# Self-attention: the transposes of the normalised rows behind the second head's transposes, their scaling on ACT behind its rounding

**Trace summary.** One profiled execution on the slowest core, in us unless ns is written; L12 is line 12 of the kernel. 1 busy time (PEld: TensorE's weight loads), 2 busy tenths in 40 slices (PEclk: granted clock), 3 DMA queues, 4 the chain that ended last, 5 costly groups with the idle time before them and its releaser, 6 DMA issues.

```text
span 3187.6 us, 80333 instructions
## 1 busy us (share of the span) xinstructions
PE 3066.3 (96%) x25636; PEld 2896.4 (91%) x25636; DVE 2413.0 (76%) x5818; ACT 2489.9 (78%) x8185; POOL 2211.0 (69%) x2692
## 2 busy tenths in 40 slices
PE   7999999999999999999999999999999999999998
PEld 6888899998898899999888989999888899999886
DVE  6888888845888888864788878873778788883577
ACT  6787788967777888976778778886777878896655
POOL 6777767777777667777776766777776676778411
PEclk9999999999999999999999999999999999999999
DMA  2000011101000001101100001110100001111200
GB/s 100 21 7 13 7 25 37 32 24 39 21 13 7 13 17 38 32 24 33 34 7 13 7 17 30 39 24 27 40 14 7 13 14 27 32 37 41 68 14 14
DMA packets 94390, 81.15 MB, mean 25 GB/s; under 512 B 76720, under 2 KB 80816, under 8 KB 94128
## 3 DMA queue, kind: packets, MB, share of 16 engines
q1 hardware_dynamic: 92400, 76.23, 8.6%
q10 hardware_dynamic: 1728, 1.61, 0.2%
HBM read 55.26 MB, written 2.10 MB: 18 GB/s over the span
## 4 chain that ended last, share of the span: by engine, by line
PE 69%; ACT 11%; issue 8%; DVE 7%; POOL 4%; DMA 1%; ACTq 0%; POOLq 0%; SPq 0%; DVEq 0%
PE sc L571 7%; PE pj L264 6%; PE pt L554 5%; PE pj L265 5%; PE pj L266 4%; PE pv L264 3%; PE po L264 3%; PE pv L266 3%; PE pv L265 3%; PE pt L960 3%; PE po L265 3%; PE po L266 3%; PE pv L544 3%; PE sc L266 3%; PE sc L264 3%
## 5 line engine op out<-in xcount | busy, mean ns | idle before, releaser
L809 POOL TENSOR_TENSOR prob<-prob,rsum 128x512 f32<-128x512 f32 x512 | 536.0, 1047 | 377.2 <-DVE rsum L717 377.0
L651 ACT ACTIVATE prob<-sc,nmax 128x256 f32<-128x256 f32 x1024 | 478.1, 477 | 213.4 <-DVE nmax L712 213.2
L721 DVE TENSOR_TENSOR ptl<-pt,pth 128x512 fp32r<-128x512 f32 x512 | 352.4, 688 | 136.1 <-ACT pth L637 127.9
L798 POOL TENSOR_TENSOR otl<-otr,oth 128x256 fp32r<-128x256 f32 x512 | 378.8, 740 | 40.2
L712 DVE TENSOR_REDUCE nmax<-sc 128x2 f32<-128x512 f32 x512 | 350.9, 686 | 53.2 <-PE sc L571 46.0
L793 POOL TENSOR_TENSOR oth<-otr,ones 128x256 fp32r<-128x256 f32 x512 | 342.7, 669 | 56.3 <-DVE otr L731 48.5
L637 ACT ACTIVATE pth<-pt 128x512 fp32r<-128x512 f32 x512 | 306.9, 599 | 83.3 <-PE pt L554 75.5
L1044 ACT ACTIVATE prob<-sc,nmax 128x77 f32<-128x77 f32 x1024 | 319.1, 324 | 17.6 <-DVE nmax L1095 10.2
L544 PE MATMUL pv<-pth,vhl 128*128 128x256 f32 x1024 | 301.8, 317 | 21.3 <-DVE otr L731 14.1
L264 PE MATMUL pj<-hTh,w0h 128*128 128x256 f32 x1024 | 315.9, 309 | 6.1 <-DVE hTl L371 3.2
L554 PE MATMUL pt<-ident,prob 128*128 128x128 f32 x2048 | 311.1, 275 | 3.8 <-POOL prob L809 2.7
(11 more groups left out here) (300 smaller groups left out, 12165.2 us busy)
## 6 DMA issues: line engine op xcount, KB each, us to landing
staged<-in_wts SPq DMA_DIRECT2D x82, 512.0 KB, 3.6
kbk<-w0h SPq DMA_DIRECT2D x192, 39.0 KB, 2.0
kbk<-w0l SPq DMA_DIRECT2D x192, 39.0 KB, 2.0
landed<-in_wts SPq DMA_DIRECT2D x13, 512.0 KB, 5.9
kbk<-w1h SPq DMA_DIRECT2D x64, 39.0 KB, 2.0
kbk<-w1l SPq DMA_DIRECT2D x64, 39.0 KB, 2.0
out_y<-otr SPq DMA_DIRECT2D x8, 256.0 KB, 2.1
xres<-in_x SPq DMA_DIRECT2D x1, 1536.0 KB, 9.2
```

What stands on the lines that cost most here:

```text
L651: last = act.activation(prob[:, j, q * S:(q + 1) * S], sc[j][:, q * S:(q + 1) * S], ACT.Exp, bias=nmax[:, j, q:q + 1], accum_out=psums[:, ...
L721: dve.tensor_tensor(ptl[:, j, :], pt[j][:, :], f(pth[:, j, :]), ALU.subtract).then_inc(a_pl, 1)
L798: pool.tensor_tensor(otl[:, m, :], otr[:, m, :], f(oth[:, m, :]), ALU.subtract)\
L809: pool.tensor_tensor(v, v, rsum[:, j, 0:2].unsqueeze(2).to_broadcast([P, 2, S]), ALU.mult).then_inc(a_nm, 1)
```

**Timings so far.**

| | before |
|---|---|
| median of 3 runs | 3187.15 us (3187.11 to 3190.31) |
| profiled execution: its time, and its span | 3189.41 us, 3187.6 us |
| PE busy | 3066.3 us (96%) |
| PE weight loads busy | 2896.4 us (91%) |
| ACT busy | 2489.9 us (78%) |
| DVE busy | 2413.0 us (76%) |
| POOL busy | 2211.0 us (69%) |
| chain that ended last | PE 69%, ACT 11%, issue 8%, DVE 7%, POOL 4%, DMA 1% |

**Computes.**

```python
for i in range(4):
    h = _ln(x, ln1_g[i], ln1_b[i])
    qkv = h @ w_qkv[i]
    q, k, v = jnp.split(qkv, 3, axis=-1)      # 16 heads of 64, 256 tokens, batch of 8
    x = _mha(_heads(q), _heads(k), _heads(v)) @ w_sa_o[i] + b_sa_o[i] + x
    h = _ln(x, ln2_g[i], ln2_b[i])            # cross-attention, then feed-forward
    ...
```

**Patch.** In slot 4 PE issues the four transposes of the normalised rows behind `turn(1)`, and so behind the 12 matmuls of the next pair's projection too, and no longer ahead of that projection. ACT issues their scaling behind `hi(1)`, no longer ahead of it. Every instruction stays what it was; only the order on two engines differs, in one slot of eight.

```diff
--- before.py
+++ after.py
@@ -574,8 +574,6 @@
                                 last.then_inc(a_sc, 1)
             if c1:
                 c_slot_pe(pe, c1, 2, "tail")
-            if new and s == A_LN:
-                ln_turn(pe, a.vuses + A_LN_USE, a.lns + 1, vb, v_full, v_free)
             if mode == "last" and s == 7:
                 b_qk_pe(pe, 0, a.uses + NPAIR, a.lns + 2, 1)
             elif new:
@@ -589,6 +587,9 @@
                 b_qk_pe(pe, 1, b0.uses + 1, b0.lns + 1, 2)
             if at(1):
                 turn(1)
+            if new and s == A_LN:
+                ln_turn(pe, a.vuses + A_LN_USE, a.lns + 1, vb, v_full, v_free)
+            if at(1):
                 out_of(1, 0)
             if at(2):
                 p = (s - 2) % NPAIR
@@ -661,10 +662,11 @@
             if mode == "first" and s == 2:
                 act.wait_ge(par_in, a.l * 32 + 32)
                 act.wait_ge(pn_in, a.l * 16 + 16)
+            if at(1):
+                hi(1)
             if new and s == A_LN:
                 ln_raw_act(act, 1 if mode == "last" else 0, a.vuses + A_LN_USE)
             if at(1):
-                hi(1)
                 halves_meet(1, 0)
             if mode == "first":
                 for i in LOW_HI[a.l > 0].get(s, ()):
```

**Effect.** About level: a run takes 0.38% more time than it did.

The changed kernel takes 3200.77 us (median of 6 runs, 3198.2 to 3201.72) against 3187.6 us (6 runs, 3187.11 to 3190.31): ratio 1.0038, 95% interval 1.0025 to 1.0051. It is 13.2 us slower, 0.41 us for each of the 32 slots that the change touches.

What follows compares the result with a forecast made beforehand. ACT, not PE, was taken to bound slot 4, its idle time delaying the next scores: 32 x 0.38 = 12 us slower, taken as 11, little from the other path; 3198 us, with 3190 to 3204 us holding 8 times in 10.

Steps and rivals of the forecast that it cites:

- The limit of the slot: Slot 4: ACT is the limit, not PE; the next slot's first scores wait for ACT's last exponentials.
- The size of the loss: ACT in slot 4: idle until the second head's transposes come, copy and exponentials slip about 0.38 us, 32 x 0.38 = 12 us.
- The PE half softens the loss: PE in slot 4: normalised rows' transposes (0.42 us) move away, so the second head's start about 790.43 instead of 790.85.
- The other path: Rounding's residue starts 0.5 us earlier, but the second product with V waits for the late copy's sum; little gained.
- The rival on the other side: Second product with V loses its 0.18 us wait, ACT's slip vanishes in slack: 3181 us; faster by over 0.2% given 0.06.
- The 1 us taken off: Sum of 12 us taken as 11, as POOL or a load may set the pace in some first batches.

**Why the prediction was right.**

**The outcome and its main cause.** The changed kernel is slower, 3200.77 us for 3187.6 us (ratio 1.0038, interval 1.0025 to 1.0051); forecast were 3198 us, 3190 to 3204. The cause is idle time on ACT in slot 4, the one slot in eight that the change touches. ACT's last exponentials of the slot release the next slot's scores on PE, so whatever ACT loses ahead of them PE loses too. Before, ACT spent the time until the second head's probabilities were transposed on scaling the normalised rows. Now the rounding of those probabilities stands first: its wait for their transposes appears 32 times more often (244 for 212) and totals 10.1 us more, 0.32 us a time. With some 0.10 us of lost overlap a slot (below) that is the 0.42 us by which 30 of the 32 slots grew.

**The limit of the slot: right.** The prediction said that ACT, not PE, sets the end of slot 4, though PE is busy for 96% of the span and ACT for 78%. The test: the scaling was moved behind ACT's last exponentials and PE's order left as in the change. PE kept all its work; only ACT had some 0.9 us less ahead of those exponentials. The kernel took 3183.01 us, and from one slot's scores to the next the slot went from 6.73 us to 6.11 us.

**The size of the loss: right within 0.04 us a slot.** Forecast was 0.38 us, counted in the second layer's first batch from the start of the scaling, 790.68, as if ACT's first exponentials had ended there. They had not: their last record ran to 790.59 + 0.20 = 790.79, so the scaling overlapped them by 0.11 us. In the changed kernel the rounding starts 0.32 us after that record has ended. The two, 0.32 us of idle time and some 0.10 us of lost overlap, make up the 0.42 us measured. The forecast is near because it counted from start to start, which holds both parts. Its 0.04 us too few lie in the transposes: they started 0.39 us earlier in the slot, not 0.42 us, and ACT started 0.64 us after their start, where the middle of the forecast was some 0.62 us. The swapped instructions themselves cost the same in either order: scaling then rounding is 0.90 + 0.63 = 1.53 us from the first start to the copy behind them, rounding then scaling 0.49 + 1.04 = 1.53 us.

**The PE half softens the loss: right.** The prediction had the second head's transposes come earlier, since those of the normalised rows had left the place ahead. With ACT's order changed and PE's kept, the wait for them was 0.71 us in the slot instead of 0.32 us, the slot grew by 0.80 us and the kernel took 3211.96 us. With PE's order changed and ACT's kept, ACT waited 0.76 us for the transposes of the normalised rows, the slot grew by 0.85 us and the kernel took 3214.04 us. The kernel before, run beside these two, took 3189.11 us. So either half costs 23 to 25 us, both together 13 us; each repairs part of what the other spoils. In all three kernels the slot grew by ACT's idle time and 0.09 to 0.10 us more.

**The other path gives nothing back: right.** The rounding's residue, what the rounded probabilities leave over, is made on DVE and starts 0.49 us earlier in the slot (0.5 us was forecast). But the second product with V also needs the sum of the two halves of the first head's product, and that needs a copy which ACT makes behind the scaling, 0.42 us later in the slot than before. PE's wait for that sum grew, from 14.1 to 21.5 us over the span. It does not set the slot's length, though: with the copy put ahead of the scaling that wait fell to 4.5 us and the kernel took 3208.25 us, more than the changed kernel. ACT then idled 0.31 us more, ahead of the copy, and the next scores waited for ACT's exponentials for 58.0 us in all instead of 29.6 us.

The two waits of that last kernel, from its list of waits (us in total, times, longest us):

```profile
PE sc L571 <- ACT prob L652: 58.0, 63, 1.4
...
PE pv L544 <- DVE otr L732: 4.5, 11, 0.8
```

**The rival on the other side: it did not happen.** It had the second product with V start without its 0.18 us wait, ACT's slip vanish in slack, and the kernel at 3181 us. The wait grew to 0.42 us. And there was no slack: PE stood idle before the next scores already, 0.15 to 0.25 us in the kernel before, and the slot behind took the same time to 0.01 us in 28 of 32 cases, so it gave nothing back. The forecast of 11 us for 13.2 us is low by 32 x 0.04 = 1.3 us; the rest is that the medians differ by 13.2 us and the two profiled executions by 12.3 us. The 1 us taken off because some first batches would lose less holds in those two: 32 x 0.42 = 13.4 us. That it came out so well is partly luck, as the prediction named POOL or a load without a row that gave the size. A load was seen to matter in the first layer's first batch alone, where the slot lost 0.17 us instead of 0.42 us. The last batch of the third layer lost 0.17 us too: in both kernels ACT's first exponentials ended 0.25 us later in that slot than in the others, so most of the wait was gone; what made them late stays open.

The Trainium skill, "PSUM — Partial Sum Buffer", section "Engine vs sequencer instructions", says that the queues of ScalarE, VectorE and GpSimdE are strict FIFO. The runs agree: with PE's order changed alone, in the second layer's first batch the rounding's transposes had ended at 795.40 and it started at 796.79, behind a scaling that had itself waited 0.76 us for its input.

**What to carry to other kernels.**

Before two instructions of one engine are swapped, ask of each when its input is there. Work that is ready belongs ahead of work that isn't: here each wait moved forward cost its whole length, 0.32 to 0.76 us a slot. Change both engines' orders to match, or neither: here either half alone cost 23 to 25 us and both 13 us. Better than either is to take work that nobody needs soon from ahead of the instruction that releases the next step, and put it behind that instruction. Here that made the kernel 6 us faster than the one before (3183.01 us for 3189.11 us), where the change made it 13 us slower (3200.77 us for 3187.6 us).

**What the runs showed of the hardware.**

- ACT's instructions overlap some of the time. The two parts of the scaling are 0.56 to 0.57 us each, and the rounding behind them starts 0.90 us after the first; the rounding is 0.60 us and the scaling behind it starts after 0.49 us. The copy from one half of the partitions to the other (64 x 256) overlaps with neither neighbour: it starts 0.62 to 0.63 us after a rounding of 0.60 us, 1.04 us after a scaling of 1.01 us, and what follows it starts 0.40 to 0.41 us after it, with its 0.38 us done. Which property of the copy does that was not tried.
- The Trainium skill, "ScalarE: Activation LUTs", section "What ACT_TABLE_LOAD costs", gives 186 ns + 0.833 ns per column for an ACTIVATE with immediate scale and bias and about 93 ns more for each pointer operand. By that section of the Trainium skill the estimates are 0.61 us for the rounding of 512 columns and 0.59 us for one scaling of 256 columns with two pointers. The traces show 0.60 us and 0.56 to 0.57 us, so they agree within 0.03 us. The same section of the Trainium skill adds that back-to-back ACTIVATEs overlap by about 93 ns. The trace agrees for most of them (the scaling starts 0.11 us before the rounding ahead of it has ended), and shows none of it around the copy.
